# An AdaLN and quantised feed-forward block on one core: transposes three samples behind, bias columns first, an earlier start of up, and the last of h in two halves

## The chip, the cores and the metric

The kernel runs on one core of a Trainium2 chip. A core has TensorE (PE, matmuls and transposes into PSUM), VectorE (DVE), ScalarE (ACT), GpSimd (POOL) and SyncE (SP, which here only issues DMAs). Each engine has its own queue of instructions and takes them in order; semaphores tie the queues together. The metric is the device time of the whole program in microseconds (us), as the median of several runs.

## The reference, cut to what matters

```python
# cond: x is (8, 512, 256), one profile (one set of weights) per sample
z = relu(x @ down_w[id] + down_b[id])                 # 256 -> 128
y = x + z @ up_w[id] + up_b[id]                       # 128 -> 256
c = (y - mean(y)) * rsqrt(var(y) + 1e-5) * ln_g[id] + ln_b[id]
# ffn: act_qdq rounds to 16 bits by the max over the WHOLE tensor
c    = act_qdq(c)
up   = act_qdq(c @ dequant(w_up).T)                   # 256 -> 768
gate = act_qdq(c @ dequant(w_gate).T)
h    = act_qdq(gate * round16(sigmoid(gate)))
o    = act_qdq(h * up)
out  = x + o @ dequant(w_down).T                      # 768 -> 256
```

Each `act_qdq` divides by one maximum over all eight samples. So the kernel has stages, and between two stages stands a global maximum: every engine reduces what it has, VectorE reduces the rest (`global_max`), TensorE spreads it over the partitions with one small matmul (`spread_max`), and only then can the rounding by it begin.

## The kernel before, in words

Eight samples (T = 8) of 512 rows each go through one after the other; t counts them from 0. The order on each engine is written out by hand. In the first stage, up to about 58 us, one sample passes these steps, which the texts below call by short names:

- **down(t)** on TensorE (`project_down`, matmuls of line 1237), **relu(t)** on ScalarE (`relu_z`, line 596), **up(t)** on TensorE (`project_up`, line 1247). It is not the feed-forward's up.
- **bias(t)** on GpSimd (`add_bias`, line 447) gives x + up_b; **y(t)** on VectorE adds up(t)'s result (line 888; sample 7 in two halves, line 900) and **stats(t)** takes its statistics (lines 867 to 874). **rstd(t)** on GpSimd raises to the power -0.5 (lines 469 and 472).
- **norm(t)** on ScalarE (`normalise`, line 621, four instructions), **turn(t)** on TensorE (`transpose_y`, line 1258, eight transposes), **scale(t)** on ScalarE (`scale_c`, line 602, two instructions, by ln_g and ln_b of the sample), **cmax(t)** on VectorE (`take_cmax`, line 805). Sample 7 is normalised by GpSimd in two halves, turned by `transpose_last` (line 1268) and scaled by `scale_last` on ScalarE (line 611) and, for its last quarter, by VectorE (line 912).

y, the normalised yn and relu's output zT each have two buffers, taken in turn by t. So y(t) waits for norm(t-2), and norm(t) waits for turn(t-2). turn has one pair of PSUM banks, so turn(t) waits for scale(t-1). The biases and ln rows of the eight samples are turned into per-partition columns by `columns` (line 1273): TensorE multiplies the rows by a one-hot matrix; down_b's columns come first, and those of ln_g and ln_b behind up(0). `keep_clock(n)` are n small matmuls (line 1226) that compute nothing and keep TensorE busy.

SyncE issues the loads in the order of the samples, the three bias tables ahead of all of them. Nothing in the diff touches its queue.

Later stages: gate's matmuls (lines 1338 and 1393), copied out of PSUM by ScalarE (line 680); then up's matmuls (line 1338), from 138.9 to 222 us without a pause, of which the first eight (pair 0) write PSUM banks 0 and 1; behind them comes `spread_max` for gate's maximum. From 202 us GpSimd rounds h, one instruction of 3072 columns per sample (`round_h`, line 558), and then u (line 571). From 225 us VectorE multiplies |h| by |u| to find o's maximum (line 1094), two instructions per sample, each with an |u| that ScalarE has written into one of two buffers in PSUM (line 759). |h| of sample 7 comes in four quarters: three by ScalarE (line 764), which stand between its instructions of line 759, and the last one by VectorE (line 1079), ahead of all products.

Of the kernel before, what the change touches and what calls it, by code (L numbers as in the profile page):

```python
# [10 lines left out]
ALU = mybir.AluOpType  # L11
# [13 lines left out]
def adaln_ffn_kernel(nc, x, x_turned, profile, down_w, down_b, up_w, up_b, ln_g, ln_b, w_gate, w_up, w_down, out):  # L25
# [29 lines left out]
    WARM = (10, 8, 8, 5, 7)  # L55
# [28 lines left out]
    with ExitStack() as ctx:  # L84
# [3 lines left out]
        def sem(name):  # L88
            return ctx.enter_context(nc.semaphore(name))
# [38 lines left out]
        def gtile(t, half=None):  # L128
            o = TI * t + TI
            return gbuf[:, bass.ds(o, TI)] if half is None else gbuf[:, bass.ds(o + HALF * half, HALF)]  # L130
# [163 lines left out]
        spilled = sem("spilled")  # L294
        reload = [sem(f"reload{i}") for i in range(T - KEEP)]
# [54 lines left out]
        def col(k):  # L350
            return sc[:, k:k + 1]
# [81 lines left out]
        def _(pool):  # L433
# [119 lines left out]
            def round_h(t):  # L553

                if t:
                    pool.wait_ge(hq_ok, t)
                    pool.wait_ge(habs_ok, sum(i < t for i in ABS_ORDER))
                pool.tensor_scalar(h16[:, 2 * TI * t:2 * TI * t + TI], gtile(t), col(K_H), -1.0, ALU.mult, ALU.mult)\  # L558
                    .then_inc(hq_ok, 1)
# [31 lines left out]
        def _(act):  # L591
# [46 lines left out]
            for t in range(1, T - 1):  # L638
                relu_z(t)
                if t >= 2:  # L640
                    scale_c(t - 2)
                normalise(t - 1)
            relu_z(T - 1)
            scale_c(T - 3)
            normalise(T - 2)
# [149 lines left out]
        def _(dve):  # L795
# [282 lines left out]
            dve.wait_ge(hq_ok, T)  # L1078
# [143 lines left out]
        def _(pe):  # L1222
            def keep_clock(n, bank=6):

                for k in range(n):
                    pe.matmul(ps[:, bank, 0:P], ident[:, :], ident[:, :], start=k == 0, stop=k == n - 1)  # L1226
# [53 lines left out]
            project_down(0)  # L1280
            keep_clock(WARM_Z)
            project_up(0)
            pe.wait_ge(prow_in, 32)
            columns(1, NPC, 6)
            for t in range(1, T):
                project_down(t)
                if t == 2:
                    pe.wait_ge(pcol_sb, 2)
                if 2 <= t < T - 1:
                    transpose_y(t - 2)  # L1290
                project_up(t)
# [18 lines left out]
            pe.wait_ge(c_sb, HC * (T - 2))  # L1310
            keep_clock(WARM[1])
# [92 lines left out]
            pe.wait_ge(gcopy_sb, gcopied(last, "P4"))  # L1404
# [3 lines left out]
            spread_max()  # L1408
            pe.wait_ge(gadd_ok, gadded(last, "o12"))
# [92 lines left out]
```

## Time and profile before

| | us |
|---|---|
| median of 3 runs | 338.86 (338.7 to 339.07) |
| profiled execution | 338.87 |
| its span | 337.0 |
| TensorE busy | 299.9 (89%) |
| VectorE busy | 279.0 (83%) |
| ScalarE busy | 190.8 (57%) |
| GpSimd busy | 152.3 (45%) |

The span is what the trace covers; 1.87 us of the profiled execution lie around it. Shares of busy time are means over all stages; the chain that ended last says for each stretch which engine was waited for. TensorE's granted clock is 1.00 nearly everywhere and falls only between about 222 and 250 us, where it has nothing to do.

```profile
## 2 busy tenths in 40 slices
PE   7989998999999999999999999940079999999996
DVE  2768898869779584888999989989999997999933
ACT  1168867132645455379999979899994720403100
PEclk9999999999999999999999999995569999999999
```

Each digit is a fortieth of the span, 8.4 us. The first seven cover the first stage.

### The profile page before, as it was taken

To read this page: it belongs to the slowest core of one execution; us is meant where nothing else is said; L and a number is where in the kernel's file an instruction comes from. 1 tells how busy PE (TensorE), PEld (TensorE's weight loads), DVE (VectorE), ACT (ScalarE), POOL (GpSimd) and SP (SyncE) were. 2 spreads that over 40 slices of the span, in tenths; PEclk is the share of its full clock that TensorE was granted. 3 is DMA by queue.
4 is the path that set the end of the run, shared out by engine and by line. 5 is a ranking of instruction groups with operands and counts; after the bars stand their busy time and mean duration, and the time that the engine had idled before them with its cause. 6 is when DMAs were issued, how large, how long until landed. Compare 5 with 4: busy or idle time off the path is not lost.

```text
span 337.0 us, 2931 instructions
## 1 busy us (share of the span) xinstructions
PE 299.9 (89%) x906; PEld 155.1 (46%) x906; DVE 279.0 (83%) x359; ACT 190.8 (57%) x199; POOL 152.3 (45%) x104
## 2 busy tenths in 40 slices
PE   7989998999999999999999999940079999999996
PEld 6556567444445444344444444410077444443443
DVE  2768898869779584888999989989999997999933
ACT  1168867132645455379999979899994720403100
POOL 0676763599999500033347009998785000000000
PEclk9999999999999999999999999995569999999999
DMA  8999800000000000004407100055753006033212
GB/s 260 350 365 386 296 1 3 0 0 0 0 2 0 0 1 0 2 0 187 187 0 303 70 0 0 3 185 222 261 204 124 2 14 234 38 122 121 77 47 94
DMA packets 14030, 35.05 MB, mean 104 GB/s; under 512 B 1320, under 2 KB 7232, under 8 KB 13248
## 3 DMA queue, kind: packets, MB, share of 16 engines
q1 hardware_dynamic: 13088, 33.58, 27.2%
q10 hardware_dynamic: 928, 1.31, 1.2%
q8 instruction: 6, 0.10, 0.1%
q14 instruction: 8, 0.07, 0.1%
HBM read 24.40 MB, written 10.49 MB: 104 GB/s over the span
## 4 chain that ended last, share of the span: by engine, by line
PE 62%; DVE 15%; POOL 9%; issue 6%; ACT 5%; DMA 2%; SPq 1%; DVEq 0%; POOLq 0%; ACTq 0%
PE ps L1338 25%; PE ps L1393 16%; PE ps L1463 8%; POOL gbuf L558 7%; PE ps L1436 6%; DVE gint L1094 3%; DVE wuT L1094 3%; PE ps L1247 2%; DMA gbuf<-in_L_cond_up_b 2%; DVE gbuf L1165 2%; DVE gbuf L1142 2%; ACT gbuf L621 1%; DVE gbuf L867 1%; PE ps L1258 1%; PE ps L1226 1%
## 5 line engine op out<-in xcount | busy, mean ns | idle before, releaser
L1338 PE MATMUL ps<-ubuf,wuT 128*128 (+1 forms) x192 | 83.0, 593 | 0.7 <-ACT gbuf L680 0.7
L1338 PEld LDWEIGHTS ps<-ubuf,wuT 128*128 128x128 f32 x192 | 36.2, 190 | 46.1 <-issue 44.4
L1226 PE MATMUL ps<-ident 128*128 128x128 f32 x140 | 21.4, 316 | 25.8 <-DVE mx L1094 22.8
L805 DVE TENSOR_REDUCE mx<-ubuf 128x1 f32<-128x1024 f32 (+1 forms) x31 | 35.0, 1178 | 1.3 <-ACT ubuf L611 0.7
L1226 PEld LDWEIGHTS ps<-ident 128*128 128x128 f32 x140 | 20.1, 228 | 27.9 <-DVE mx L1094 23.4
L1393 PE MATMUL ps<-ubuf,gbuf 128*128 128x512 f32 x72 | 32.0, 594 | 0.3 <-ACT gbuf L662 0.3
L805 DVE TENSOR_REDUCE mx<-gbuf 128x1 f32<-128x1536 f32 (+1 forms) x18 | 27.9, 1566 | 5.2 <-ACT gbuf L662 4.9
L680 ACT ACTIVATE gbuf<-ps 128x512 f32<-128x512 f32 x36 | 21.5, 597 | 16.5 <-PE ps L1393 16.4
L558 POOL TENSOR_SCALAR gbuf<-gbuf,sc 128x3072 int16<-128x3072 f32 x8 | 22.6, 2824 | 17.8 <-DVE sc L825 17.0
L700 ACT ACTIVATE ubuf<-ps 128x1024 f32<-128x1024 f32 x24 | 23.1, 1011 | 2.7 <-PE ps L1338 2.7
L447 POOL TENSOR_TENSOR gbuf<-gbuf 128x1024 f32<-128x1024 f32 x8 | 20.1, 2512 | 10.0 <-DMA gbuf<-in_L_cond_up_b 10.0
L1165 DVE SCALAR_TENSOR_TENSOR gbuf<-ps,sc,gbuf 128x512 f32<-128x512 f32 (+1 forms) x23 | 16.4, 724 | 9.5 <-PE ps L1463 9.5
L534 POOL TENSOR_SCALAR gint<-gbuf,sc 128x1536 int16<-128x1536 f32 (+1 forms) x3 | 5.9, 1972 | 35.1 <-DVE sc L825 29.4
L1393 PEld LDWEIGHTS ps<-ubuf,gbuf 128*128 128x128 f32 x72 | 13.5, 190 | 17.3 <-issue 15.8
L1338 PE MATMUL ps<-ubuf,gbuf 128*128 128x512 f32 x48 | 20.8, 594 | 0.7 <-DVE ubuf L929 0.7
L1436 PE MATMUL ps<-ubuf,wdT 128*128 128x512 f32 (+1 forms) x52 | 20.8, 561 | 0.4 <-ACT ubuf L772 0.4
L1393 PE MATMUL ps<-gbuf 128*128 128x512 f32 x48 | 20.9, 592 | 0.0
L1463 PE MATMUL ps<-gbuf 128*128 128x512 f32 (+1 forms) x48 | 19.0, 542 | 0.3 <-DVE gbuf L1165 0.3
L759 ACT ACTIVATE ps<-ubuf,sc 128x1536 int32<-128x1536 f32 x12 | 18.3, 1538 | 1.3 <-DVE mx L1094 0.8
L571 POOL TENSOR_SCALAR ubuf<-ubuf,sc 128x3072 int16<-128x3072 f32 (+1 forms) x7 | 17.2, 2459 | 2.9 <-ACT ps L759 2.8
L1247 PE MATMUL ps<-gbuf 128*128 128x256 f32 x64 | 15.4, 383 | 2.2 <-ACT gbuf L596 1.4
L1237 PE MATMUL ps<-ubuf,gbuf 128*128 128x512 f32 x32 | 17.0, 657 | 0.4 <-DMA gbuf<-in_L_cond_down_w 0.4
(157 smaller groups left out, 574.0 us busy)
## 6 DMA issues: line engine op xcount, KB each, us to landing
up_spill<-ubuf SPq DMA_DIRECT2D x4, 1536.0 KB, 5.0
gbuf<-in_x SPq DMA_DIRECT2D x8, 512.0 KB, 8.1
ubuf<-in_x_turned SPq DMA_DIRECT2D x7, 512.0 KB, 8.9
ubuf<-up_spill SPq DMA_DIRECT2D x2, 1536.0 KB, 8.4
gbuf<-up_spill SPq DMA_DIRECT2D x4, 768.0 KB, 5.0
out<-gbuf SPq DMA_DIRECT2D x11, 256.0 KB, 2.0
gbuf<-in_x_turned SPq DMA_DIRECT2D x4, 512.0 KB, 4.5
gbuf<-in_x_turned SPq DMA_DIRECT2D x8, 256.0 KB, 3.4
```

The source lines that it names most:

```text
L558: pool.tensor_scalar(h16[:, 2 * TI * t:2 * TI * t + TI], gtile(t), col(K_H), -1.0, ALU.mult, ALU.mult)\
L680: act.activation(to[:, S * unit:S * (unit + 1)], ps[:, bank + unit, :], ACT.Copy).then_inc(gcopy_sb, 1)
L700: act.activation(ubuf[:, o:o + 2 * S], ps[:, 2 * q:2 * q + 2, :], ACT.Copy).then_inc(pair_sb, 1)
L805: return dve.tensor_reduce(o, i, axes, ALU.max, apply_absolute_value=True)
L1094: dve.tensor_tensor_reduce(out=waste[n % 2], in0=habs(t)[:, o:o + HALF], in1=ua[n % 2].bitcast(I32), scale=1.0, scalar=0.0, op0=ALU.mult, ...
L1165: dve.scalar_tensor_tensor(to[:, lo:hi], ps[:, source, lo:hi], col(S_O), x[:, lo:hi], ALU.mult, ALU.add)\
L1226: pe.matmul(ps[:, bank, 0:P], ident[:, :], ident[:, :], start=k == 0, stop=k == n - 1)
L1247: ins = pe.matmul(ps[:, YB + 2 * (t % 2) + q // 2, H * (q % 2):H * (q % 2 + 1)], zT[t % 2][:, P * q:P * (q + 1)], wu[t], start=True, stop= ...
L1338: ins = pe.matmul(ps[:, j, :], wT[:, I * c + P * j:I * c + P * (j + 1)], ubuf[:, bass.ds(TE * position + S * c, S)], start=c == 0, stop=c ...
L1393: pe.matmul(ps[:, bank + unit, :], w, moving, start=fresh, stop=True, skip_group_check=not fresh).then_inc(gprod_ps, 1)
L1436: ins = pe.matmul(ps[:, 2 * s + c, a:b], wdT[:, H * j + P * c:H * j + P * (c + 1)], oq32[s][:, S * j + a:S * j + b], start=j == a == 0, st ...
L1463: ins = pe.matmul(ps[:, bank, lo:hi], weights[name](i), operand(p, name)[:, S * i + lo:S * i + hi], start=fresh and i == 0, stop=i == IC / ...
```

## The change

Four things are edited; the rest of the diff follows from them.

1. turn(t-3) in the place of turn(t-2) between down(t) and up(t) on TensorE, and scale(t-3) for scale(t-2) on ScalarE. At the end of the stage norm(6) comes ahead of scale(5). `keep_clock` ahead of sample 7's transposes has 4 matmuls for 8, and waits for y of sample 7 and not for scale(5).
2. `columns` of ln_g and ln_b stand ahead of down(0) and not behind up(0). The keep-clock matmuls between down(0) and up(0) write bank 5, as bank 6 holds those columns.
3. The feed-forward's up waits for two of the three copies of gate's last product (banks 0 and 1) ahead of pair 0, and for the third only behind `spread_max`.
4. `round_h` of sample 7 is two instructions of 1536 columns, the later columns first, with a semaphore of their own; VectorE's quarter of |h| waits for that half alone.

```diff
-    WARM = (10, 8, 8, 5, 7)
+    WARM = (10, 4, 8, 5, 7)
...
-                pool.tensor_scalar(h16[:, 2 * TI * t:2 * TI * t + TI], gtile(t), col(K_H), -1.0, ALU.mult, ALU.mult)\
-                    .then_inc(hq_ok, 1)
+                cuts = ((HALF, TI, late_hq_ok), (0, HALF, hq_ok)) if t == T - 1 else ((0, TI, hq_ok),)
+                for lo, hi, done in cuts:
+                    pool.tensor_scalar(h16[:, 2 * TI * t + lo:2 * TI * t + hi], gtile(t)[:, lo:hi], col(K_H), -1.0, ALU.mult, ALU.mult)\
+                        .then_inc(done, 1)
...
             for t in range(1, T - 1):
                 relu_z(t)
-                if t >= 2:
-                    scale_c(t - 2)
+                if t >= 3:
+                    scale_c(t - 3)
                 normalise(t - 1)
             relu_z(T - 1)
+            scale_c(T - 4)
+            normalise(T - 2)
             scale_c(T - 3)
-            normalise(T - 2)
             scale_last(0, range(HC))
...
-            dve.wait_ge(hq_ok, T)
+            assert lo >= HALF
+            dve.wait_ge(late_hq_ok, 1)
...
             columns(0, 1, 7)
-            project_down(0)
-            keep_clock(WARM_Z)
-            project_up(0)
             pe.wait_ge(prow_in, 32)
             columns(1, NPC, 6)
+            project_down(0)
+            keep_clock(WARM_Z, bank=5)
+            project_up(0)
             for t in range(1, T):
                 project_down(t)
-                if t == 2:
+                if t == 3:
                     pe.wait_ge(pcol_sb, 2)
-                if 2 <= t < T - 1:
-                    transpose_y(t - 2)
+                if t >= 3:
+                    transpose_y(t - 3)
                 project_up(t)
             transpose_y(T - 3)
...
-            pe.wait_ge(c_sb, HC * (T - 2))
-            keep_clock(WARM[1])
+            pe.wait_ge(y_sb, T + 1)
+            keep_clock(WARM[1], bank=5)
             transpose_last(0)
             transpose_y(T - 2)
...
-            pe.wait_ge(gcopy_sb, gcopied(last, "P4"))
+            pe.wait_ge(gcopy_sb, gcopied(last, "P4", 1))
             pe.wait_ge(wT_sb, copied)
...
             project(wuT, KEEP, GPLAIN, range(1))
             spread_max()
+            pe.wait_ge(gcopy_sb, gcopied(last, "P4"))
             pe.wait_ge(gadd_ok, gadded(last, "o12"))
```

TensorE in the first stage, before, from down(5) on: down(5), turn(3), up(5), then down(6), turn(4), up(6), then down(7) and up(7) with nothing between, turn(5), and the transposes of w_gate (L1304).

```order
L1237 MATMUL ps<-ubuf,gbuf 128x512 x2
L1258 MATMUL ps<-ident,gbuf 128x128 x8
L1247 MATMUL ps<-gbuf 128x256 x4
L1237 MATMUL ps<-ubuf,gbuf 128x512 x2
L1258 MATMUL ps<-ident,gbuf 128x128 x8
L1247 MATMUL ps<-gbuf 128x256 x4
L1237 MATMUL ps<-ubuf,gbuf 128x512 x2
L1247 MATMUL ps<-gbuf 128x256 x4
L1258 MATMUL ps<-ident,gbuf 128x128 x8
L1304 MATMUL ps<-ident,ubuf 128x128 x12
```

The same place now (L1242 is down, L1263 turn, L1252 up):

```order
L1242 MATMUL ps<-ubuf,gbuf 128x512 x2
L1263 MATMUL ps<-ident,gbuf 128x128 x8
L1252 MATMUL ps<-gbuf 128x256 x4
L1242 MATMUL ps<-ubuf,gbuf 128x512 x2
L1263 MATMUL ps<-ident,gbuf 128x128 x8
L1252 MATMUL ps<-gbuf 128x256 x4
L1242 MATMUL ps<-ubuf,gbuf 128x512 x2
L1263 MATMUL ps<-ident,gbuf 128x128 x8
L1252 MATMUL ps<-gbuf 128x256 x4
L1263 MATMUL ps<-ident,gbuf 128x128 x8
L1309 MATMUL ps<-ident,ubuf 128x128 x12
L1231 MATMUL ps<-ident 128x128 x4
```

The groups of turn are of samples 2, 3, 4 and 5 now, where they were 3, 4 and 5; sample 7 has one between its down and up too.

ScalarE at the end of the first stage, before: scale(4), norm(5), relu(7), scale(5), norm(6), half of sample 7, scale(6), a quarter of sample 7.

```order
L602 ACTIVATE ubuf<-ps,ubuf 128x512 x2
L621 ACTIVATE gbuf<-gbuf,ubuf 128x256 x4
L596 ACTIVATE gbuf<-ps,ubuf 128x512
L602 ACTIVATE ubuf<-ps,ubuf 128x512 x2
L621 ACTIVATE gbuf<-gbuf,ubuf 128x256 x4
L611 ACTIVATE ubuf<-ps,ubuf 128x256 x2
L602 ACTIVATE ubuf<-ps,ubuf 128x512 x2
L611 ACTIVATE ubuf<-ps,ubuf 128x256
```

And now, from scale(3) on (L599 relu, L605 scale, L624 norm, L614 sample 7's scaling):

```order
L605 ACTIVATE ubuf<-ps,ubuf 128x512 x2
L624 ACTIVATE gbuf<-gbuf,ubuf 128x256 x4
L599 ACTIVATE gbuf<-ps,ubuf 128x512
L605 ACTIVATE ubuf<-ps,ubuf 128x512 x2
L624 ACTIVATE gbuf<-gbuf,ubuf 128x256 x4
L605 ACTIVATE ubuf<-ps,ubuf 128x512 x2
L614 ACTIVATE ubuf<-ps,ubuf 128x256 x2
L605 ACTIVATE ubuf<-ps,ubuf 128x512 x2
L614 ACTIVATE ubuf<-ps,ubuf 128x256
```

Behind relu(7) stands scale(4), then norm(6), and scale(5) behind it.

## Rows read from the trace of the kernel before

**Rows 1.** The chain that ended last, in order of time, sample 6: start, length, what
```profile
41.12 1.09 PE ps L1258 x8
```

**Rows 2.** Timeline, samples 2, 4 to 7: start, length, engine, line, what [idle before <-releaser]
```profile
21.68 0.67 ACT L596 ACTIVATE gbuf<-ps,ubuf 128x512 f32<-128x512 f32 x1
...
22.82 1.89 PE L1247 MATMUL ps<-gbuf 128*128 128x256 f32 x8
...
32.44 1.89 PE L1247 MATMUL ps<-gbuf 128*128 128x256 f32 x8
...
37.03 1.89 PE L1247 MATMUL ps<-gbuf 128*128 128x256 f32 x8
...
40.98 0.67 ACT L596 ACTIVATE gbuf<-ps,ubuf 128x512 f32<-128x512 f32 x1
...
42.05 1.89 PE L1247 MATMUL ps<-gbuf 128*128 128x256 f32 x8
...
45.70 0.69 ACT L596 ACTIVATE gbuf<-ps,ubuf 128x512 f32<-128x512 f32 x1
...
46.49 1.97 PE L1247 MATMUL ps<-gbuf 128*128 128x256 f32 x8 [0.82 <-issue]
```

**Rows 3.** Timeline of VectorE around the sum of sample 6
```profile
42.09 2.34 DVE L805 TENSOR_REDUCE mx<-ubuf 128x1 f32<-128x1024 f32 x2
...
44.35 1.22 DVE L888 TENSOR_TENSOR gbuf<-ps,gbuf 128x1024 f32<-128x1024 f32 x1
```

**Rows 4.** Timeline of the normalisation's end, samples 5 to 7
```profile
48.73 0.20 POOL L472 TENSOR_TENSOR ubuf<-ubuf 128x4 f32<-128x4 f32 x1
...
49.36 1.45 ACT L602 ACTIVATE ubuf<-ps,ubuf 128x512 f32<-128x512 f32 x2 [2.98 <-PE ps L1258]
...
50.70 2.07 ACT L621 ACTIVATE gbuf<-gbuf,ubuf 128x256 f32<-128x256 f32 x4
...
54.06 0.61 PE L1268 MATMUL ps<-ident,gbuf 128*128 128x128 f32 x4
...
54.30 1.44 ACT L602 ACTIVATE ubuf<-ps,ubuf 128x512 f32<-128x512 f32 x2
...
55.05 0.53 DVE L912 TENSOR_SCALAR ubuf<-ps,ubuf 128x256 f32<-128x256 f32 x1
...
55.78 1.81 DVE L805 TENSOR_REDUCE mx<-ubuf 128x1 f32<-128x1024 f32 x2 [0.20 <-ACT ubuf L602]
```

**Rows 5.** Timeline of the start
```profile
7.21 3.71 PE L1237 MATMUL ps<-ubuf,gbuf 128*128 128x512 f32 x4 [0.40 <-DMA gbuf<-in_L_cond_down_w]
...
13.75 1.05 PE L1273 MATMUL ps<-hot,gbuf 8*128 8x8 f32 x8
...
15.05 1.23 DVE L888 TENSOR_TENSOR gbuf<-ps,gbuf 128x1024 f32<-128x1024 f32 x1 [2.30 <-POOL gbuf L447]
```

**Rows 6.** Timeline at the first matmuls of up
```profile
138.92 3.70 PE L1338 MATMUL ps<-ubuf,wuT 128*128 128x512 f32 x8 [0.69 <-ACT gbuf L680]
...
141.83 0.17 DVE L812 TENSOR_REDUCE pm<-mx 128x1 f32<-128x18 f32 x1
...
142.46 0.38 PE L1324 MATMUL ps<-ident,pm 128*128 128x128 f32 x2
```

**Rows 7.** Timeline where h is rounded and the products begin
```profile
224.72 3.01 ACT L759 ACTIVATE ps<-ubuf,sc 128x1536 int32<-128x1536 f32 x2
...
225.87 0.95 DVE L1079 TENSOR_REDUCE gbuf<-gbuf 128x768 int16<-128x768 int16 x1 [0.44 <-POOL gbuf L558]
...
227.67 0.92 ACT L764 ACTIVATE gbuf<-gbuf,sc 128x768 int16<-128x768 f32 x1
...
228.53 3.22 ACT L759 ACTIVATE ps<-ubuf,sc 128x1536 int32<-128x1536 f32 x2
```

**Rows 8.** Groups by line and form, GpSimd: line, what, count, busy, mean ns
```profile
L558 POOL TENSOR_SCALAR gbuf<-gbuf,sc 128x3072 int16<-128x3072 f32 x8 | 22.6, 2824 | 17.8 <-DVE sc L825 17.0
...
L571 POOL TENSOR_SCALAR ubuf<-gbuf,sc 128x1536 int16<-128x1536 f32 x4 | 6.1, 1544 | 1.3 <-ACT ps L759 1.3
```

More of the change, by code:

```diff
@@ L294, in adaln_ffn_kernel @@
         spilled = sem("spilled")
+        late_hq_ok = sem("late_hq_ok")
         reload = [sem(f"reload{i}") for i in range(T - KEEP)]
```

## The prediction, made blind

> **What bounds the kernel now.** I read the chain of waits first, to see which engine is waited for in each stage. From 60 us to 201 us it is TensorE nearly alone, from 202 to 226 us GpSimd rounding h, from 226 to 256 us the product loop of VectorE and ScalarE. In the first stage no engine is the bound: the chain runs around a loop of two samples, y(t), stats(t), rstd(t), norm(t), turn(t), up(t+2), y(t+2). [rows 1] is turn(4) in it: 1.09 us, released by norm(4). Next I read the timeline of that stage for what stands beside the chain. In [rows 2] up(2) begins at 22.82 and up(6) at 42.05, although relu(2) and relu(6), the other thing they need, were done at 22.35 and 41.65. [rows 3] shows VectorE, whose two cmax end just as y(6) starts, [rows 4] the end of the stage, where scale(5) stands ahead of norm(6). Of the later stages I read the two places that the change touches [rows 6, 7].
>
> **The change part by part.**
>
> *The loop of two samples.* turn(t-2) no longer stands between norm(t-2) and up(t). What is late next is relu(t): it stands behind norm(t-2) on ScalarE both before and now. From a relu's end to the up that waits for it 0.10 us pass (45.70 + 0.69 to 46.49 [rows 2]); I take 0.12. So up(2) could start at 21.68 + 0.67 + 0.12 = 22.47 for 22.82, 0.35 earlier, and up(6) in its loop at 41.77 for 42.05, 0.28 earlier; the loop of sample 4 is like that of 6. up(4) is then 0.35 + 0.28 = 0.63 earlier, relu(6) too, up(6) 0.91.
>
> Samples of odd number follow from these: from up(6) to up(7), where no turn stood between, 4.44 us passed; from up(4) to up(5) 4.59 [rows 2]. With turn(2) long ready, 4.44 is what is left, for turn's 1.09 us fit beside relu's wait. So up(5) and y(5) are 0.63 + 0.15 = 0.78 earlier.
>
> y(6) then hangs on VectorE: before it come stats(5), cmax(2) and cmax(3). By y(5) it is 0.78 earlier. But cmax(3) needs scale(3), which has moved behind relu(6): 40.98 - 0.63 = 40.35, relu 0.67, scale 1.45 [rows 4], cmax 1.17 (half of 2.34 [rows 3]) is 43.64, and y(6) starts 0.08 ahead of that end as before (44.43 to 44.35): 43.56, which is 0.79 earlier. Both agree; a new wait of VectorE's is just not there. I take 0.78 for y(6), y(7) and what follows from them.
>
> *The end of the stage.* rstd(6) was done at 48.73 + 0.20 = 48.93, but norm(6) began only at 50.70, behind scale(5), which waited 2.98 us for turn(5) [rows 4]. Now: rstd(6) 48.15, norm(6) 48.2 to 50.27, scale(5) to 51.7, turn(6) 1.09 to 52.86 and scale(6) 1.44 to 54.34, for 55.74 before. Beside it the last transposes of sample 7 wait for GpSimd, so they come at 54.06 - 0.78 = 53.28; 0.61 for them, 0.05 to the next engine and 0.53 for line 912 give 54.45. The last two reductions start at the later of the two, 54.45 for 55.78: 1.33 us earlier. The bounds are 0.78 (the reordering gives nothing of its own) and 1.44 (only scale(6) counts). The shorter keep-clock group costs nothing, since it ends ahead of the transposes that it stands before.
>
> *Columns first.* Eight small passes of 1.05 us [rows 5] go ahead of down(0), which began at 7.21 and took 3.71. up(0) and y(0) have room: y(0) waited for bias(0), 2.30 us of it idle, until 15.05, and GpSimd's work hung on a DMA. So this costs nothing for sample 0 and takes 1.05 us from between up(0) and down(1). y(1) gains some of it, but rstd(1) then stands behind bias(2) on GpSimd and the even samples carry the chain. I take 0, from 0 to 0.3 gained.
>
> *Up earlier.* TensorE sat 0.69 us idle until the third copy [rows 7]. Pair 0 needs two copies, and the second ends a whole copy earlier, so the idle time goes: 0.68. (If a part of it stayed, up to 0.27, the result would be the same, for this reason:) behind eight matmuls stands the spread of gate's maximum, and VectorE has that maximum at 141.83 + 0.17 = 142.00, on a path that this edit leaves as it was. Before, TensorE came to it at 142.46; now at 141.78, and waits until 142.06. What stays is 0.40 us, and as TensorE is without a gap from there to 201, it stays to the end. Bounds: 0.3 and 0.68.
>
> *h in two halves.* GpSimd took 1.54 us for a piece of 1536 columns and 2.82 for one of 3072 [rows 8], so two are 0.26 more. Its eighth sample ended at about 225.8, where VectorE's quarter of line 1079 began after 0.44 us idle [rows 7]; the late half is done at 225.8 - 2.82 + 1.54 = 224.5. So the quarter could start at 225.87 - 0.44 = 225.43, when VectorE's own small steps end: 0.4 earlier. But the third product waits for |u| from ScalarE, and ScalarE is busy without a gap from 224.72: two of line 759, the quarter of line 764 at 227.67, and only at 228.53 the next |u| [rows 7]. VectorE's earlier start does not move that. I take 0.05, with 0 and 0.41 as bounds. GpSimd's 0.26 more delay u's rounding, which waits for ScalarE later anyway; at nothing.
>
> *Sum.* 1.33 + 0.40 + 0.05 = 1.78. The profiled execution took 338.87 (span 337.0 and 1.87 around it), which is 0.01 above the median of the runs: 338.87 - 1.78 = 337.09, so **337.1 us**.
>
> A word on the clock. The page's PEclk line reads 9 in every slice of the first stage, with transposes of up to 20 in a row before 51 us. The Trainium skill (TensorE: Matmul & The Clock Gate, Part 4: PE-mode transpose) says that a transpose doesn't count as work to the activity monitor as a matmul does. By it, halving the keep-clock group among the transposes could let the clock fall to 1.2 GHz; by the row it stays at 2.4 GHz.
>
> **The rivals.**
>
> *The loop does not get shorter (0.18).* relu(t) starts where norm(t-2) ends, and anything that holds ScalarE up, such as scale(t-3) between relu and norm, gives the saved 0.3 us back. Then y(6) moves little, cmax(3) waits behind scale(3), and of the first stage only the reordering at its end stays, 1.33 - 0.78 = 0.55. Total 0.55 + 0.40 + 0.05 = 1.0: 337.9. For it: scale(3) and cmax(3) meet within 0.01. Against it: ScalarE has idle time in each sample, 4.2 us busy (0.67 + 1.45 + 2.07) of 4.8.
>
> *The early quarter of h counts in full (0.08).* If ScalarE's |u| is not what the third product waits for, 0.41 for 0.05: 336.7. Against it are the two rows at 227.67 and 228.53.
>
> *The clock falls at the end of the first stage (0.05).* turn(6) and sample 7's transposes at half rate cost 1.09 + 0.61 = 1.7 more us, and nearly nothing is left: 338.8. TensorE's idle times there get shorter, which speaks against it. The rule that stands for it is the one named above.
>
> *The rows of ln_g and ln_b come late (0.04), the slower case.* TensorE now stands before down(0) until they have landed. Before, nothing shows when that was: they were waited for at 13.75 without idle time, and their DMAs were issued ahead of down_w's, which landed by 7.21 [rows 5]. up(0) was over at 13.75 and y(0) began at 15.05, so down(0) may start 1.3 us late, at 8.5, before y(0) feels it. Landing at 13.75 they would put down(0) at 14.8, 6.3 later than that, and the whole chain with it: 337.1 + 6.3 = 343.4. It decides from a landing at 8.5 - 1.05, about 7.4, on and turns the sum to slower at 7.4 + 1.8 = 9.2. The Trainium skill (DMA: Bandwidth & Descriptors, Two DMAs through the same engine are not ordered) says that the order of issue guarantees nothing of the order of completion, so that the row of down_w does not exclude it.
>
> *Half-way cases (0.10):* the first stage gains 0.3 or less through an idle time that I don't see, 338.1 to 338.5.
>
> **How the numbers follow.** Forecast (336.7 to 337.5): 0.55. With the rivals 337.9 (0.18) and 336.7 (0.08) that is 0.81 clearly faster; a run can tell 0.2% from no change, that is 0.68 us, so faster begins at 338.18. The half-way cases and the clock are mostly within 0.2%, the late rows and what I have not thought of are slower. Faster 0.82, same 0.12, slower 0.06. The range goes from 336.5 (front 1.44, up 0.68, some of h) to 338.3.
>
> **What would show it.** In the profile after: up(2) about 0.3 after norm(0)'s end less than before (22.5), y(6) near 43.6 with cmax(3) ending just before; norm(6) near 48.2 and ahead of scale(5); the last reductions near 54.45; no idle time before up's first matmul, and a short one, near 0.3, before the spread at its eighth; line 1079's successor 0.4 earlier but the third product not more than 0.1. It is wrong if down(0) starts after 8.5, if VectorE waits for ScalarE ahead of cmax(3), or if TensorE waits for anything new between 143 and 201 us.

## The result

The median of 12 runs is 338.18 us (337.05 to 339.22) for the changed kernel and 339.9 us (338.7 to 341.24) for the kernel before, taken with it. The ratio is 0.9946 with a 95% interval of 0.9927 to 0.9965: 1.2 to 2.5 us faster, 1.8 in the middle. Forecast were 1.78 us and 337.1. The difference is the one that was forecast; the time itself is 1.1 above 337.1, as the kernel before had a median of 339.9 here and not of 338.86.

The profiled execution of the changed kernel says less: it took 338.12 us with a span of 336.3, only 0.7 below the 337.0 of before. The page's slices look nearly as before; of TensorE's first seven, one reads a tenth less:

```profile
## 2 busy tenths in 40 slices
PE   7979998999999999999999999930079999999996
...
DVE  1968998869689584988999989999999997999933
ACT  1049877132646455379999978899984720403100
...
PEclk9999999999999999999999999995569999999999
```

So two questions are open. Where do the 0.7 us of this pair of traces come from, and why do twelve runs show 1.8?

### The pair of traces, stretch by stretch

The timeline of the start (line 1278 is `columns`, 1242 down, 864 VectorE's work on the weights of w_gate, 892 y):

```profile
7.01 1.87 PE L1278 MATMUL ps<-hot,gbuf 8*128 8x8 f32 x8 [0.21 <-DMA gbuf<-in_L_cond_ln_b]
...
8.81 3.78 PE L1242 MATMUL ps<-ubuf,gbuf 128*128 128x512 f32 x4
...
11.41 3.85 DVE L864 TENSOR_TENSOR ubuf<-gint,gbuf 128x1536 f32<-128x1536 int16 x1
...
15.92 1.22 DVE L892 TENSOR_TENSOR gbuf<-ps,gbuf 128x1024 f32<-128x1024 f32 x1 [0.66 <-PE ps L1252]
```

The eight passes of columns waited for ln_b's rows until 7.01 and took 1.87 us, where they took 1.05 behind up(0) [rows 5]. down(0) began at 8.81 and not 7.21, and y(0) at 15.92 and not 15.05, now released by up(0) and not by GpSimd: 0.87 us lost that the prediction gave as nothing. up(0) ended 2.07 us later than before, at 15.88 for 13.81: 1.60 of that is the later start of down(0), and most of the rest is up(0) itself, which took 2.35 us for 1.96. Not all of the 0.87 is TensorE's: VectorE itself was busy until 15.26, so y(0) could not have begun before that in this profile, and TensorE's share is 0.66.

The chain that ended last, in order of time, samples 4 and 5:

```profile
31.59 0.87 PE ps L1263 x8
32.47 0.23 issue
32.70 1.97 PE ps L1252 x8
34.66 1.72 PE ps L1242 x4
36.38 0.88 PE ps L1263 x8
37.25 0.04 issue
37.30 1.98 PE ps L1252 x8
```

Before, this chain ran through all engines, with turn(t-2) behind norm(t-2) [rows 1]. Now it is down, turn, up, down, turn, up: TensorE has nearly become the bound of the loop, with 0.23 us left in which up(4) waits for relu(4). From up(4) to up(6), which the timeline has at 42.08, two samples take 9.38 us, 9.61 before [rows 2]. From y(5) on the chain leaves TensorE and runs through VectorE (stats(5), cmax(2), cmax(3)) to y(6): 5.38 us from y(5) to y(6), 5.39 before. So what up(6) won on top does not reach y(6).

The end of the stage, from ScalarE's and VectorE's timeline (L473 rstd, L624 norm, L605 scale, L1263 turn, L1273 the last transposes, L916 and L809 VectorE's last quarter and reductions):

```profile
49.06 0.20 POOL L473 TENSOR_TENSOR ubuf<-ubuf 128x4 f32<-128x4 f32 x1
...
49.29 2.08 ACT L624 ACTIVATE gbuf<-gbuf,ubuf 128x256 f32<-128x256 f32 x4 [1.17 <-POOL ubuf L473]
...
51.28 1.43 ACT L605 ACTIVATE ubuf<-ps,ubuf 128x512 f32<-128x512 f32 x2
...
52.85 1.06 PE L1263 MATMUL ps<-ident,gbuf 128*128 128x128 f32 x8
...
54.92 0.54 DVE L916 TENSOR_SCALAR ubuf<-ps,ubuf 128x256 f32<-128x256 f32 x1 [0.37 <-PE ps L1273]
...
55.43 1.22 DVE L809 TENSOR_REDUCE mx<-ubuf 128x1 f32<-128x1024 f32 x1
```

norm(6) starts 0.23 us behind rstd(6)'s own start and not 1.97 behind it [rows 4], and scale(5) follows. From y(6), at 44.68, to the last reductions 10.75 us pass, 11.43 before.

Up's first matmuls (L1343), VectorE's maximum of gate (L816) and its spread (L1329):

```profile
137.72 3.69 PE L1343 MATMUL ps<-ubuf,wuT 128*128 128x512 f32 x8
...
141.48 0.17 DVE L816 TENSOR_REDUCE pm<-mx 128x1 f32<-128x18 f32 x1
...
141.71 0.49 PE L1329 MATMUL ps<-ident,pm 128*128 128x128 f32 x2 [0.29 <-DVE pm L816]
```

The idle 0.69 of [rows 6] is gone, and the spread waits for the maximum (0.29 idle). It begins 0.23 behind the maximum's start and not 0.63.

Where the products begin (L763 |u| and L768 the quarter on ScalarE, L1084 VectorE's quarter, L1099 the products):

```profile
224.07 3.01 ACT L763 ACTIVATE ps<-ubuf,sc 128x1536 int32<-128x1536 f32 x2
...
224.81 0.95 DVE L1084 TENSOR_REDUCE gbuf<-gbuf 128x768 int16<-128x768 int16 x1
...
227.01 0.92 ACT L768 ACTIVATE gbuf<-gbuf,sc 128x768 int16<-128x768 f32 x1
...
227.84 2.99 ACT L763 ACTIVATE ps<-ubuf,sc 128x1536 int32<-128x1536 f32 x2
...
229.50 1.75 DVE L1099 CUSTOM_DVE_ANT_0 wuT<-gbuf,ps 128x1536 f32<-128x1536 int16 x1 [0.30 <-issue]
```

The quarter on VectorE starts 0.74 us behind ScalarE's first |u|, 1.15 before [rows 7], so 0.41 earlier; but the third product starts at 229.50, 0.30 idle, behind the |u| that ScalarE began at 227.84.

In one table, each stretch from one fixed point to the next:

| stretch | before | after | measured | forecast |
|---|---|---|---|---|
| to y(0) | 15.05 | 15.92 | +0.87 | 0 |
| y(0) to y(6) | 29.30 | 28.76 | -0.54 | -0.78 |
| y(6) to c's maximum | 13.27 | 12.60 | -0.67 | -0.55 |
| gate's maximum to h's | 58.39 | 58.10 | -0.29 | -0.40 |
| up's maximum to the products' | 32.43 | 32.39 | -0.04 | -0.05 |
| sum | | | -0.67 | -1.78 |

The rest is equal within 0.04 in each stretch. The pair of traces differs from the forecast by its start above all. The four other stretches add up to 1.54 us.

### The profile page after: what moved, and what is told of

Same layout as the page of the kernel before. It is cut to its first block, busy times and chain, and to the rows that moved or that the text cites. A ratio compares the mean times of both kernels' runs of the same rounds, so it can differ in the third digit from the quotient of the medians.

```text
span 336.3 us, 2916 instructions
## 1 busy us (share of the span) xinstructions
PE 301.2 (90%) x898; PEld 156.4 (47%) x898; DVE 281.1 (84%) x359; ACT 190.6 (57%) x199; POOL 151.5 (45%) x105
## 4 chain that ended last, share of the span: by engine, by line
PE 68%; DVE 19%; issue 5%; ACT 4%; DMA 2%; POOL 1%; SPq 0%; DVEq 0%; ACTq 0%; POOLq 0%
PE ps L1343 28%; PE ps L1398 14%; PE ps L1469 9%; PE ps L1442 6%; PE ps L1242 4%; PE ps L1252 4%; DVE mx L809 3%; DVE gint L1099 2%; DVE wuT L1099 2%; ACT ps L763 2%; DVE gbuf L1170 2%; DMA gbuf<-in_L_cond_ln_b 2%; DVE gbuf L1147 2%; PE ps L1263 1%; DVE wuT L1133 1%
## 5 line engine op out<-in xcount | busy, mean ns | idle before, releaser
L1343 PE MATMUL ps<-ubuf,wuT 128*128 (+1 forms) x192 | 83.0, 593 | 0.0
L1343 PEld LDWEIGHTS ps<-ubuf,wuT 128*128 128x128 f32 x192 | 36.2, 190 | 45.2 <-issue 44.4
L809 DVE TENSOR_REDUCE mx<-ubuf 128x1 f32<-128x1024 f32 (+1 forms) x31 | 35.0, 1178 | 0.4 <-ACT ubuf L704 0.3
L809 DVE TENSOR_REDUCE mx<-gbuf 128x1 f32<-128x1536 f32 (+1 forms) x18 | 27.9, 1566 | 5.2 <-ACT gbuf L666 4.9
L1398 PE MATMUL ps<-ubuf,gbuf 128*128 128x512 f32 x72 | 32.0, 594 | 0.3 <-ACT gbuf L666 0.3
L561 POOL TENSOR_SCALAR gbuf<-gbuf,sc 128x3072 int16<-128x3072 f32 (+1 forms) x9 | 22.9, 2544 | 17.8 <-DVE sc L829 17.0
L448 POOL TENSOR_TENSOR gbuf<-gbuf 128x1024 f32<-128x1024 f32 x8 | 18.9, 2365 | 11.3 <-DMA gbuf<-in_L_cond_up_b 11.3
L1343 PE MATMUL ps<-ubuf,gbuf 128*128 128x512 f32 x48 | 20.8, 594 | 0.7 <-DVE ubuf L933 0.7
L763 ACT ACTIVATE ps<-ubuf,sc 128x1536 int32<-128x1536 f32 x12 | 18.2, 1535 | 1.4 <-DVE mx L1099 1.0
L624 ACT ACTIVATE gbuf<-gbuf,ubuf 128x256 f32<-128x256 f32 x28 | 14.6, 590 | 7.7 <-POOL ubuf L473 7.7
L1252 PE MATMUL ps<-gbuf 128*128 128x256 f32 x64 | 16.1, 395 | 2.7 <-issue 1.6
```

Source lines behind the costliest of these rows:

```text
L561: pool.tensor_scalar(h16[:, 2 * TI * t + lo:2 * TI * t + hi], gtile(t)[:, lo:hi], col(K_H), -1.0, ALU.mult, ALU.mult)\
L763: act.activation(ua[n % 2].bitcast(I32), half_of(t, half), ACT.Abs, scale=col(K_U)).then_inc(uabs_ok, 1)
L809: return dve.tensor_reduce(o, i, axes, ALU.max, apply_absolute_value=True)
L1252: ins = pe.matmul(ps[:, YB + 2 * (t % 2) + q // 2, H * (q % 2):H * (q % 2 + 1)], zT[t % 2][:, P * q:P * (q + 1)], wu[t], start=True, stop= ...
L1343: ins = pe.matmul(ps[:, j, :], wT[:, I * c + P * j:I * c + P * (j + 1)], ubuf[:, bass.ds(TE * position + S * c, S)], start=c == 0, stop=c ...
L1398: pe.matmul(ps[:, bank + unit, :], w, moving, start=fresh, stop=True, skip_group_check=not fresh).then_inc(gprod_ps, 1)
```

## The experiments

There are twelve runs: those named e1 share one chip, those named e2 another and those named e3 a third, and each ratio is to executions of the kernel before on the same chip. Because single profiles turned out to differ at the start, the stretches of the table above are compared and not only the spans.

### The two kernels again: how much does one and the same program vary?

> The kernel before, unchanged, for a profile on the same chip as the three others and for the spread of one and the same program. Ratio 1.000. If a start of its own decides (when the first weights land, how long TensorE's first matmuls take), y of sample 0 begins at another time than 15.05 us in this profile, and the span moves with it one for one; if the start is the same on each chip, the span is 337.0 within 0.3.

Median 339.19 us (12 runs), ratio 0.9994 (0.9973 to 1.0014); the profile has a span of 336.7. y(0) began 0.44 us earlier than in the first profile and the span is 0.3 shorter, so not quite one for one. The 35 executions of the same kernel beside these 12 have a median of 340.1: two medians of one program lie 0.9 us apart.

> The changed kernel, unchanged, on the same chip. Theory A (its profile is typical: 0.87 us lost before y of sample 0, about 1.2 won back in the first stage, 0.3 at up): 0.7 us, ratio 0.998. Theory B (the first profile caught a slow start, the columns of biases cost little in most runs): 1.8 us, ratio 0.9946 as in the twelve runs.

Median 338.8 us, ratio 0.9962 (0.9941 to 0.9984); span 336.6 in its profile. y(0) began at 14.61 in this profile of before and at 15.99 in that of after; the other stretches came out within 0.04 of the table, but for 29.46 from y(0) to y(6) before. The ratio lies between the two theories (0.998 and 0.9946).

The list of spans of all executions told more. Those of the 35 executions of the kernel before fall into two groups, 19 from 337.9 up, most near 338.5, the others near 336.9, with none between 337.2 and 337.9. Of the 12 of e1_before only three are from 338.0 up, and two, 337.4 and 337.8, lie close to the gap or in it. The mean granted clock of the whole span goes with the groups: it is 0.955 to 0.960 in each execution from 337.9 up, and 0.965 in most of the others. So TensorE's clock is lower somewhere in the upper group. The changed kernel's spans lie from 334.9 to 337.7. The lowest of each are 336.7 and 334.9: 1.8 apart. So the change gives about what was forecast when nothing else comes in, though the changed kernel's execution at 334.9 was not profiled; and what comes in adds up to 2.8 us.

### Columns behind up(0) again, and between down(0) and up(0)

```diff
-            pe.wait_ge(prow_in, 32)
-            columns(1, NPC, 6)
             project_down(0)
-            keep_clock(WARM_Z, bank=5)
+            keep_clock(WARM_Z)
             project_up(0)
+            pe.wait_ge(prow_in, 32)
+            columns(1, NPC, 6)
```

> The changed kernel with the columns of ln_g and ln_b behind up(0) again (keep-clock back in bank 6), all else as changed. Theory A (columns first cost 0.87 us, as they wait for their rows and run at the slow rate of the start): y of sample 0 back at 15.05, 0.5 to 0.9 us faster than the changed kernel, ratio to before about 0.9945 or less. Theory B (columns first cost nothing in sample 0 and take 1 us from sample 1): as fast as the changed kernel or 0.3 us slower.

Median 338.64, ratio 0.9945 (0.992 to 0.997). The ratio is the one that theory A asks for, but the median is only 0.16 below that of e1_after, and the intervals overlap. y(0) began at 14.63, but the span of the profile is 337.0, more than that of the changed kernel. y(0) to y(6) took 30.35 us, 1.6 more than in any profile of the changed kernel.

> The changed kernel with the columns of ln_g and ln_b between down(0) and up(0), where TensorE waits for relu(0), and without the two keep-clock matmuls that stood there. Theory A: neither sample 0 nor sample 1 pays for the columns: as cols_late or up to 0.3 us better, the best of the four. If the columns at that place still run at the slow rate (1.87 us against a wait of about 0.95), up(0) is late by up to 0.9, of which y of sample 0 has 1.3 to spare: no loss either.

Median 338.44, ratio 0.9962 (0.9932 to 0.9991), spans from 334.8 to 338.9, that of the profile 337.4: neither expectation held. y(0) to y(6) took 30.37.

Both profiles lose their time at the same place. The timeline of e1_cols_late there (L1242 down(2), L624 norm(0), L599 relu(2), L1252 up(2), L1242 down(3)):

```profile
17.60 1.88 PE L1242 MATMUL ps<-ubuf,gbuf 128*128 128x512 f32 x4
...
19.26 2.08 ACT L624 ACTIVATE gbuf<-gbuf,ubuf 128x256 f32<-128x256 f32 x4 [3.61 <-POOL ubuf L473]
...
21.24 0.67 ACT L599 ACTIVATE gbuf<-ps,ubuf 128x512 f32<-128x512 f32 x1
...
22.01 2.39 PE L1252 MATMUL ps<-gbuf 128*128 128x256 f32 x8 [2.53 <-issue]
...
24.19 3.19 PE L1242 MATMUL ps<-ubuf,gbuf 128*128 128x512 f32 x4
```

Its windows come next (us; then busy time of PE, PEld, DVE, ACT and POOL with the number of instructions, PEclk, DMA share, GB/s):

```profile
20.00:23.00 3.00, 0.99 (x5) 0.92 (x6) 1.59 (x8) 1.91 (x4) 2.75 (x4) 1.00 1.06 381
23.00:26.00 3.00, 3.00 (x8) 1.74 (x7) 1.53 (x2) 2.08 (x4) 2.31 (x2) 0.57 1.04 384
26.00:29.00 3.00, 3.00 (x15) 1.96 (x14) 1.63 (x10) 1.39 (x3) 1.18 (x3) 0.86 1.06 389
29.00:32.00 3.00, 3.00 (x13) 1.87 (x12) 1.75 (x3) 2.78 (x7) 2.35 (x2) 1.00 1.06 384
```

down(2) is over at 19.48, and up(2) has to wait for norm(0) and relu(2): TensorE does nothing for 2.53 us. Then its granted clock is 0.57 from 23 to 26 us and 0.86 from 26 to 29, that is 1.2 GHz for a part of each and 2.4 GHz again after it. down(3) took 3.19 us for down(2)'s 1.88, and y(2) to y(3) 5.77 us and not 4.6. In the changed kernel's own profiles down(2) came late enough that up(2) waited 1.11 there, and the clock stayed at 1.00. The late start of the changed kernel thus covered another loss.

The place of the columns alone does not uncover it. In both profiles with the fall down(0) took 1.95 or 1.96 us. In e2_tail_old (below), which has its columns behind up(0) too, it took 3.75; there down(2) ended at 21.25, TensorE was idle for 0.82 us, and the clock stayed at 1.00. Since y(0) waits in all three for GpSimd or for VectorE's own earlier work and not for TensorE, a quick down(0) puts TensorE further ahead of y(0), and so of norm(0), which up(2) needs. Nor does the idle time always bring the fall: in e1_before TensorE waited 2.23 us ahead of turn(0), and the clock stayed at 1.00.

### Keeping TensorE busy ahead of up(2)

```diff
             for t in range(1, T):
                 project_down(t)
+                if t == 2:
+                    keep_clock(4)
+                    pe.wait_ge(yn_ok, 1)
+                    keep_clock(2)
```

> As e1_cols_late, with four keep-clock matmuls between down(2) and the wait for relu(2), and two more once norm(0) is done, where TensorE sat idle for 2.53 us in that profile before its granted clock fell to 0.57 (23 to 26 us). Theory C (that idle time sets off the fall, and the fall costs 1.2 to 1.7 us in about half of the executions): the fall at 23 us is gone, y(2) to y(3) take 4.6 us and not 5.77, spans lie in one group near 335.0, and the median is 1 to 2 us below the changed kernel's. Theory D (the two groups of spans have another cause, such as the transfers): spans still lie in two groups, 335 and 337.

Median 337.06 us (336.84 to 337.57, 6 runs), ratio 0.9905 (0.9881 to 0.9928), spans 334.9 to 335.5. Theory C holds, theory D falls. The windows of the first two stretches:

```profile
20.00:23.00 3.00, 3.00 (x19) 2.35 (x18) 2.59 (x11) 2.05 (x5) 1.95 (x2) 1.00 1.05 379
23.00:26.00 3.00, 3.00 (x13) 1.86 (x12) 1.74 (x3) 1.93 (x4) 2.92 (x3) 1.00 1.06 388
```

TensorE was busy for all of the first window and the clock stayed at 1.00. y(2) to y(3) took 4.61. These windows alone would prove little, as down(0) took 3.63 us in this profile and down(2) ended late, at 21.12; the six spans in one group are the evidence, and the pair of profiles under e3_keep_mid. The ratio puts this version about 3.2 us below the kernel before (0.0095 of 339.9). Of that, 1.9 lie between the lowest spans of the two (336.8 and 334.9), and the rest is there because 10 of the 17 executions beside it were in the upper group. Its median is 1.1 and 1.7 below the two of the changed kernel, which ran apart from it.

The same cure for the kernel before, only with four such matmuls ahead of turn(0):

```diff
                 if t == 2:
                     pe.wait_ge(pcol_sb, 2)
+                    keep_clock(4)
```

> The kernel before with four keep-clock matmuls between down(2) and turn(0), all else unchanged. The kernel before shows two groups of spans too, about 336.9 and 338.5. Theory C: the upper group goes, the median falls to about 338.7, ratio near 0.996. Theory D: no change, two groups, ratio 1.000.

Median 339.03, ratio 0.9975 (0.9956 to 0.9995). None of its 12 spans was above 337.5, where 10 of 17 of the kernel before beside it were from 338.2 up. So a large part of the executions of the kernel before, from 3 of 12 to 10 of 17 in the lists here, lose about 1.6 us at this idle time. Its profiles shown here are all of the other part, which is why no trace of before shows the loss itself.

```profile
20.00:23.00 3.00, 1.92 (x16) 1.68 (x15) 1.79 (x8) 2.39 (x6) 2.75 (x2) 1.00 1.07 386
```

Its TensorE is busy for 1.92 of the first window's 3.00 us; in e1_before it was 1.36.

### Columns first, with the idle time cured

The changed kernel, and the one with columns between down(0) and up(0), each with the lines of e2_keep added:

> The changed kernel (columns first) with the paced keep-clock matmuls between down(2) and up(2), so that it differs from e2_keep only by the place of the columns. Theory A (columns first cost 0.87 us at y of sample 0): y(0) near 15.9 and not 14.8, spans about 0.9 to 1.1 above e2_keep's 335.1, median near 338.0, and one group of spans again. Theory B (columns first are free): as e2_keep, 337.1.

Median 337.5 us (337.09 to 339.04, 10 runs), ratio 0.9948 (0.9926 to 0.9971), nine of ten spans from 335.1 to 335.6 and one at 336.9. In its profile y(0) began at 15.26:

```profile
6.22 1.53 PE L1278 MATMUL ps<-hot,gbuf 8*128 8x8 f32 x10
...
7.68 1.98 PE L1242 MATMUL ps<-ubuf,gbuf 128*128 128x512 f32 x4
...
15.26 1.22 DVE L892 TENSOR_TENSOR gbuf<-ps,gbuf 128x1024 f32<-128x1024 f32 x1 [2.30 <-POOL gbuf L448]
```

Here down(0) took 1.98 us and not 3.78, TensorE's matmuls having reached their full rate in time for it. Then the columns do not delay y(0), which was released by GpSimd again. So the 0.87 us is paid where down(0) still runs at the slow rate, as in both profiles of the changed kernel (y(0) at 15.92 and 15.99). With the columns behind up(0) the slow rate costs nothing there: down(0) took 3.63 us in e2_keep and 3.75 in e2_tail_old, and y(0) began at 14.77 and 14.66. For these ten executions theory B's nothing is nearly right: the nine spans are like the seven low ones of e3_keep_mid on the same chip (335.1 to 335.5).

For the changed kernel as it stands it is not. Of the 24 executions in the result and in e1_after, 11 have a span from 335.9 to 336.6 at a mean clock of 0.962 to 0.964, like the two that were profiled, which had no fall of the clock. Of e1_cols_late and e1_cols_mid the nine with 0.963 or 0.964 all lie from 334.8 to 335.4. So in nearly half of its executions there the changed kernel loses about 1 us to its columns, by its spans; how often the slow start comes differs between the lists, and why is open.

> As e2_keep, with the columns of ln_g and ln_b between down(0) and up(0) in the place of the two keep-clock matmuls. Expected: y(1) about 1 us earlier, but y(2) hangs on norm(0) and relu(2), so the span is that of e2_keep within 0.2 (median 336.9 to 337.3). If the longer idle time ahead of up(2) (down(2) ends 1 us earlier) sets off the fall of the clock in spite of the paced matmuls, a second group of spans near 336.8 comes back.

Median 337.3 us (8 runs), ratio 0.9942 (0.992 to 0.9963), seven spans from 335.1 to 335.5, one at 336.7. As expected no gain over e2_keep. Its profile and that of e1_cols_mid are the fairest pair on the fall of the clock: the edits differ by the added lines alone, down(0) took 1.96 us in both, and down(2) ended at 19.89 in e1_cols_mid and at 19.39 here.

```profile
20.00:23.00 3.00, 1.56 (x10) 1.25 (x9) 1.92 (x9) 2.24 (x5) 2.82 (x2) 1.00 1.05 382
23.00:26.00 3.00, 3.00 (x13) 1.84 (x12) 1.63 (x3) 2.07 (x4) 2.58 (x3) 1.00 1.06 390
```

Where e1_cols_mid had a granted clock of 0.62 from 23 to 26 us, this one has 1.00, and y(0) to y(6) took 28.66 us for 30.37. The lone high spans here and in e3_after_keep were not profiled; that they are the fall of the clock again is an inference.

### The end of the first stage

The order of norm(6) and scale(5) as before, in the kernel of e1_cols_late:

```diff
-            scale_c(T - 4)
-            normalise(T - 2)
-            scale_c(T - 3)
+            scale_c(T - 4)
+            scale_c(T - 3)
+            normalise(T - 2)
```

> As e1_cols_late, but norm(6) stands behind scale(5) again, as before the change. Read from the stretch of y(6) to the final maximum of c: 13.27 us before (44.35 to 57.62), 12.60 in the changed kernel. Theory A (the reordering is what shortened that stretch): 13.2 to 13.3 here. Rival (the shorter stretch came from turn(5) being no longer needed so early, that is from three behind alone): 12.6 to 12.8.

y(6) to c's maximum took 12.81 (43.73 to 56.54). Neither side was right: the reordering is worth 0.21, and most of the 0.67 comes from something else. In [rows 4]'s stretch of the kernel before, eight keep-clock matmuls started when scale(5) ended and stood in front of sample 7's transposes. That was tested alone:

```diff
-    WARM = (10, 8, 8, 5, 7)
+    WARM = (10, 4, 8, 5, 7)
...
-            pe.wait_ge(c_sb, HC * (T - 2))
-            keep_clock(WARM[1])
+            pe.wait_ge(y_sb, T + 1)
+            keep_clock(WARM[1], bank=5)
```

> The kernel before with only the keep-clock group ahead of sample 7's transposes changed: 4 matmuls for 8, and waiting for y of sample 7 and not for scale(5). The prediction held it for free, and the stretch from y(6) to c's maximum (13.27 before, 12.60 changed, 12.81 with the old order of norm(6) and scale(5)) leaves about 0.46 of 0.67 without the reordering. Theory (the group stood in front of transposes that were ready at 51.83 and began at 52.75): 12.8 here. Rival (the 0.46 came from turning three behind): 13.27.

12.94 (44.13 to 57.07): where 12.8 was expected; 0.33 of the 0.67 are this edit alone. The timeline of e3_warm_only (L1226 keep-clock, L1268 sample 7's first transposes):

```profile
50.26 1.06 PE L1226 MATMUL ps<-ident 128*128 128x128 f32 x8
...
51.68 0.66 PE L1268 MATMUL ps<-ident,gbuf 128*128 128x128 f32 x4 [0.37 <-POOL gbuf L479]
```

The group is over at 51.3, TensorE then idles 0.37 us until GpSimd has its half, and the transposes follow at once. From the two kernels the reordering has 0.21 and the group 0.33; the 0.13 between these and 0.67 belongs to turning three behind or to both together, and was not taken apart. Nor was it tested which half of the group's edit counts, the four matmuls fewer or the earlier wait. Differences this small can be read because the stretch repeats: 12.60 or 12.61 in each of the eight profiles with all parts of the change in it, and 13.27 to 13.29 in the four with none.

### Up alone

```diff
-            pe.wait_ge(gcopy_sb, gcopied(last, "P4"))
+            pe.wait_ge(gcopy_sb, gcopied(last, "P4", 1))
             pe.wait_ge(wT_sb, copied)
...
             spread_max()
+            pe.wait_ge(gcopy_sb, gcopied(last, "P4"))
             pe.wait_ge(gadd_ok, gadded(last, "o12"))
```

> The kernel before with only the early start of up (two copies waited for, the third behind the spread). Read from the final maximum of gate to that of h: 58.39 us before (141.83 to 200.22), 58.10 in the changed kernel. Expected here: no idle time ahead of up's first matmul, a wait of about 0.3 ahead of the spread, 58.1 between those maxima and 0.3 us less span than a run of the kernel before in the same state. Rival: the gain comes with the shifts of the first stage and is not here: 58.4.

58.11 (141.76 to 199.87), as in the changed kernel. The spread had waited 0.29 us for the maximum and starts 0.23 behind its start, as there. The span of this one execution was 337.1 and so not 0.3 shorter, as was expected; but from the products' maximum to the output it took 0.38 us more than the first profile of before (3.05 for 2.67, see the end), which covers the 0.29. So only the stretch counts.

### What holds the third product

```diff
-    LAST_HABS_AFTER = (1, 8, 10)
+    LAST_HABS_AFTER = (5, 8, 10)
```

> As e2_keep, with ScalarE's first quarter of |h| of sample 7 four |u| later (behind n = 5 and not n = 1). Theory (ScalarE holds the third product back, not h's last half): the third product starts 1.67 us behind the second and not 2.06, about 0.4 earlier; if the quarter then finds no free time behind n = 5, that 0.4 or more is lost again there, and the stretch from up's maximum to that of the products stays at 32.4 or is up to 0.5 longer. Rival (VectorE or the second buffer holds it): the third product still starts 2.06 us behind the second.

The timeline of e3_quarter, from the second product on (ScalarE's quarter is L768):

```profile
226.89 1.75 DVE L1099 CUSTOM_DVE_ANT_0 gint<-gbuf,ps 128x1536 f32<-128x1536 int16 x1
227.01 3.22 ACT L763 ACTIVATE ps<-ubuf,sc 128x1536 int32<-128x1536 f32 x2 [0.48 <-DVE mx L1099]
...
228.68 1.75 DVE L1099 CUSTOM_DVE_ANT_0 wuT<-gbuf,ps 128x1536 f32<-128x1536 int16 x1
...
233.63 0.92 ACT L768 ACTIVATE gbuf<-gbuf,sc 128x768 int16<-128x768 f32 x1
...
236.11 1.75 DVE L1099 CUSTOM_DVE_ANT_0 wuT<-gbuf,ps 128x1536 f32<-128x1536 int16 x1 [0.52 <-issue]
```

The third product starts 1.79 us behind the second, 2.06 in e2_keep: 0.27 earlier, for 0.4 expected, as ScalarE's next |u| now waits 0.48 for its buffer. Behind the quarter's new place a product comes late instead (0.52 idle at 236.11), and the stretch takes 32.61, 0.23 more than e2_keep's 32.38. So ScalarE's quarter held the third product, as the prediction said, and not h's last half; with the quarter out of the way ScalarE waits for one of its two buffers instead, so that 0.27 us are won of the 0.4. Counted from up's maximum, the third product starts 7.02 us behind it after the change and 7.07 before: the 0.05 that was forecast.

## Why the prediction was right, and where its steps were not

- **The total** (1.78 us, 337.1): measured 1.8 by the ratio, 1.8 between the lowest spans (336.7 and 334.9). But that the two agree so well is luck. The medians hold two effects that the prediction did not have: the slow start with columns first, which only the changed kernel pays (about 1 us), and the fall of the clock ahead of up(2), which both have in part of their executions (about 1.6 us). The first makes the difference smaller; the second moves it either way, with the share of executions that it strikes. And the four stretches that were forecast to gain gave 1.54 us in the traces.
- **The loop of two samples** (up(2) 0.35 and up(6) 0.91 earlier): right in kind, relu(t) and TensorE come next. Counted from y(0), up(6) is 0.84 earlier. "With turn(2) long ready, 4.44 is what is left" was mis-sized: a turn between down and up leaves 4.60 (32.70 to 37.30), since TensorE is itself the bound then. That is 0.15 of the 0.24 by which the stretch y(0) to y(6) missed (0.54 for 0.78); the other 0.09 is y(4), 0.54 earlier for 0.63. In e2_keep, which has no clock trouble, y(6) came at 43.59 for the forecast's 43.57, but by luck: y(0) was 0.28 early there, and from it to y(6) 28.82 us passed for the forecast's 28.52.
- **A new wait of VectorE's for scale(3)**: none, as forecast. In the profile after, scale(3) ended at 43.34, and VectorE went from cmax(2) into cmax(3) without idle time.
- **The end of the stage** (0.55): 0.67. The step that failed is "The shorter keep-clock group costs nothing, since it ends ahead of the transposes that it stands before". With its new wait it gained 0.33 by itself, as the old group stood behind scale(5) and kept TensorE until 52.75, while GpSimd's half was ready at 51.83; norm(6) ahead of scale(5) gave 0.21 and not all 0.55. The sum of that paragraph has a slip too: 53.28 + 0.61 + 0.05 + 0.53 is 54.47, not 54.45.
- **Columns first** (0, up to 0.3 gained): wrong. They took 1.87 us for 1.05 at that place, down(0) was 1.60 late, past the 1.3 of room that the prediction had counted itself, and the slow rate went on into up(0). The price of 1.05 was read from a row in which TensorE ran at nearly twice the rate. Where down(0) had that rate too (e3_after_keep), nothing was lost.
- **Up earlier** (0.40): 0.29. The wait became one for gate's maximum, as forecast, and 0.40 of the spread's start was won; but a spread that waits has its result 0.52 us after it starts, where it was 0.42 with its weights loaded ahead (at 142.06, for a start at 142.46). The term lacked these 0.10. The idle 0.69 us that the prediction takes from [rows 7] stands in [rows 6].
- **h in two halves** (0.05): 0.04, for the reason given.
- **The clock.** The prediction looked for it among the transposes at the end of the stage, where no profile shows it below 1.00. It falls after the idle time ahead of up(2), a place that the prediction did not look at, though it had named the reason for that idle time: relu(t) "stands behind norm(t-2) on ScalarE both before and now", whatever TensorE has done before. The Trainium skill (TensorE: Matmul & The Clock Gate, HAM oscillation — how this bites in real kernels) says that idle gaps between groups of matmuls let the clock fall; the trace of e1_cols_late agrees, 0.57 behind an idle time of 2.53 us, while e1_before shows 1.00 behind one of 2.23.
- **The rows coming late** was the rival with the right place: the wait for ln_b's rows lasted until 7.01, near the 7.4 from which it was to decide, and cost 0.21 us of idle time and not 6.3. In e1_after the columns did not wait at all, and y(0) was as late (15.99): the rate cost the time, and not the rows.

## What to carry to other kernels

Making a side branch earlier (here sample 1) can lengthen the idle time in front of the true bound, and if the engine that waits is TensorE, the clock can fall and take back as much as the edit brings (1.6 us here for 1.8): put something cheap into each idle time that an edit lengthens, paced by the semaphore that it waits for. And where single profiles of one program differ by as much as the edit is worth, compare stretches between fixed points, look at the list of all spans for groups, and price a moved instruction by the rate of the place that it goes to.

## What the hardware showed that was not expected

- One program's executions fell into groups of spans 1.6 us apart with everything else equal (336.9 and 338.5 for the kernel before), and four matmuls of 128 columns in one idle time removed the upper one (0 of 12 above 337.5, for 11 of 17 beside them).
- TensorE's first real matmuls came at two rates with the same granted clock of 1.00 in the profile: down(0) took 3.71 us in one execution of the kernel before and 1.96 in another, the latter nearly the same as at any later place (1.88 to 1.98). Of the 14 profiles of this study five have the slow rate. The profile's clock does not show this; the durations do.
- From the products' maximum to the first matmul of the output 2.66 to 2.67 us passed in the profiles with a granted clock of 0.83 or more between 250 and 254 us, but for one with 2.82 at 0.88, and 3.04 to 3.14 in the four with 0.70 to 0.74. No experiment was made on this; why it costs 0.4 is open.
- VectorE's instruction of 1536 columns ahead of y(0) (line 860 before, 864 after) and GpSimd's bias(0) overlap, and whichever starts second takes longer. Where GpSimd began first, VectorE's took 3.78 to 3.85 us and bias(0) 2.35 to 2.91 (nine profiles); where VectorE began first or with it, its took 1.76, and bias(0) 3.31 to 3.57 in the three profiles that show it by itself. Either way y(0) could begin only about 4 us after the two had met, between 14.61 and 15.45 in the twelve profiles in which TensorE was not late. No experiment was made on this.
